# Mixture-of-experts stages unrolled with all weights loaded at once, and a rearranged preparation of the second attention

## The chip, the cores and the metric

One NeuronCore of a Trainium2 chip runs the whole program. The metric is the device time of one execution in microseconds (us); the profile adds one execution with every instruction's times.

## The reference

`x` is (2, 1024, 128) float32. Four residual steps follow one another, each on a layer norm of `x`:

```
x = x + attention_a(layernorm(x))   # 16 heads of 8, rotary, causal
x = x + ffn(layernorm(x))
x = x + attention_b(layernorm(x))   # 16 heads of 64, biases, rotary, not causal; weights bfloat16
x = x + ffn(layernorm(x))           # the same weights as before

def ffn(x):                          # 2 shared and 8 routed experts, hidden width 256
    logits = x @ router_w.T + expert_bias
    rw, sel = top_k(logits, 2); rw = softmax(rw)
    combine = einsum("tk,tke->te", rw, one_hot(sel, 8))
    out = sum over e of combine[:, e] * ((silu(x @ w1[e].T) * (x @ w3[e].T)) @ w2[e].T)
    return out + sum over shared i of the same without a weight
```

Every expert is computed for all 2048 tokens; the routing weight of an unchosen expert is zero.

## The kernel before

Everything stays on chip between the steps: `X` holds the tokens in rows, `xh` and `xl` the transposed layer norm as a high and a low part, so that a float32 product is three matmuls (high x low, low x high, high x high). PSUM is one tile `PS` of 8 banks. Each stage is a block in which every engine has its own list of instructions; engines meet only by semaphores, and all of them meet where a block ends. The stages are `attention_a`, `experts` (e1), `attention_b`, `experts` (e2); each begins with `layernorm_transposed`, beside which loads and first preparations run (`prepare`).

**`experts`.** 10 experts (first the two shared), 4 column tiles of 512 tokens each: 40 quarters n, and 80 half steps w (a quarter has two halves of the hidden width). `up(w)` is six matmuls into banks w%2 and 2+w%2, ScalarE makes `sl` by Silu, VectorE multiplies it with the other bank to `G` (`gate`), ScalarE copies the high part `Gh` (`high`), VectorE subtracts the low part `Gl` (`low`), and `down(n)` is six matmuls into bank 4+n%2. VectorE multiplies that with the routing weights `cw` into `tmp` (`weigh`, L961), and GpSimd adds `tmp` to the accumulator `acc` (L857). TensorE runs three w ahead. The loop body is two experts; it stands three times (first, a loop over the middle ones, last: `each_pair`).

Weights: SP loads one expert into `raw[j]` (two buffers, L831), GpSimd splits it into `wh[j]` and `wl[j]` (`split`, L792 and L794), and only then the next load of that buffer is issued. Routing: TensorE makes the logits after `up` of w=2 (L899, L900); VectorE does the 19 small steps `route(s)`, two per w from w=1 to 7 and again from w=9; ScalarE takes one exponential between (L938), a change of its function table. After the last step TensorE transposes the result into bank 7 and VectorE copies it to `cT` at w=15 (L1024). SP stores `cT` to memory (L835) and reads back, for each routed expert, its 2048 weights into all 128 partitions: 1 MB into `cw[j]` (two buffers, L838), each issued when the buffer's last user is done. For the shared experts `cw` is filled with ones (L845). At the end TensorE transposes `acc` when all 40 additions are done (L915), and VectorE adds it to `X` (L1035).

**`attention_b`.** After the layer norm a block prepares. TensorE multiplies the tokens by the value weights, 16 tiles of 128 tokens, each 1024 wide: a bias matmul (a row of ones times `brow`, L1213) and two more per half (L1214, L1215), in three pairs of banks. ScalarE evacuates each tile (L1224) into one of four buffers `vp` (the two probability buffers and the two output buffers), SP stores it to `v_b` in memory (L1187). Between the first tiles TensorE makes the eight projections of the first pair of heads (`project`, L1114 and L1115), one bank for all, VectorE rotates each (`rotate`, L1129), and GpSimd builds the high and low parts (`make_parts`: L1141, L1144, L1146), first for queries, then for keys. After store 13 SP issues six copies (`load_qk`, L1085 and L1086) that bring head 0's parts to their place; then stores 14 and 15, and waits for all stores. VectorE adds the output bias `bob` to `X` (L1240).

Then the pairs of heads: scores (L193, L195), maximum (L233), exponential (L239), transposes of the probabilities (L207), their parts (L253, L259), values (L224), for each of 16 query tiles k. In the first pair SP starts with `load_v` (L1089) and head 1's `load_qk`; GpSimd starts with splitting the values (L1096, L1098), copies `Wo` to float32 (L1273), and stages weights and biases of the next pair (L1135, L1136). TensorE makes the next pair's projections between its score and transpose instructions, one per k, from k=0.

## Time and profile before

| what | value |
|---|---|
| median of 3 runs | 1661.32 us (1657.39 to 1661.92) |
| the profiled execution | 1660.0 us |
| its span, first to last instruction | 1658.1 us |
| mean granted TensorE clock | 0.963 |
| busy share TensorE / VectorE / ScalarE / GpSimd | 91% / 82% / 60% / 31% |
| e1, from its first matmul to its last addition | 365.0 to 557.2 us |
| preparation block of the second attention | 572.3 to 615.0 us |
| e2, likewise | 1459.4 to 1652.4 us |

The profile is read by stretches: what counts is where TensorE rests, and what its releaser waited for. In rows of the timeline the columns are start in us, length in us, engine, line, operation, out<-in, count, and in brackets the idle time before it and what ended it; PEld is the weight load of a matmul, SPq the issue of a DMA. Matmuls overlap, so their spacing and not their length gives the pace. L and a number is a line of the kernel before.

### The profile page before, as it was taken

The page shows a single profiled execution, that of the slowest core. Times are in us where ns is not written, and L with a number is a line of the kernel's source. Part 1 is how long each engine was busy: PE and PEld are TensorE (multiplying, and loading weights), DVE is VectorE, ACT ScalarE, POOL GpSimd, SP SyncE. Part 2 cuts the span into 40 slices and gives each one's busy share as a digit, 9 for nine tenths or more (in the row PEclk, how much of TensorE's full clock was granted, in tenths as well). Part 3 has the DMA queues.
Part 4 walks back from the last instruction along what each step waited for, and adds up shares of the span by engine and source line. Part 5 has one row for each costly group of instructions (what it writes and reads, how often), then busy time and mean ns, then how long its engine had stood idle before and what let it go on. Part 6 is the DMA issues. An engine that isn't in the chain of part 4 may idle for free. (4 is left out here: it accounts for less than half of the span.)

```text
span 1658.1 us, 26399 instructions
## 1 busy us (share of the span) xinstructions
PE 1513.3 (91%) x8338; PEld 1205.7 (73%) x8338; DVE 1361.2 (82%) x2224; ACT 996.5 (60%) x1704; POOL 506.7 (31%) x478
## 2 busy tenths in 40 slices
PE   5699999969899668999999999999999999687997
PEld 4355556547688447888888888888888888575886
DVE  7867677558689728999999999999999999766886
ACT  5256555635455246777777777777777777443553
POOL 4111212122454233322333223333223330113543
PEclk9899999979899788999999999999999999888999
DMA  4500010000454282234422334322344223002522
GB/s 141 155 20 20 20 35 5 1 30 7 98 83 84 109 263 53 66 76 89 89 58 53 79 76 89 78 54 58 76 89 89 53 54 71 20 10 72 79 88 58
DMA packets 82584, 113.82 MB, mean 69 GB/s; under 512 B 6881, under 2 KB 61153, under 8 KB 82402
## 3 DMA queue, kind: packets, MB, share of 16 engines
q1 hardware_dynamic: 82530, 113.12, 28.9%
q8 instruction: 31, 0.51, 0.1%
q14 instruction: 23, 0.19, 0.0%
HBM read 46.86 MB, written 15.86 MB: 38 GB/s over the span
## 5 line engine op out<-in xcount | busy, mean ns | idle before, releaser
L253 ACT ACTIVATE ab_PTh<-PS 128x512 fp32r<-128x512 f32 x512 | 278.6, 596 | 212.3 <-PE PS L207 212.2
L259 DVE TENSOR_TENSOR ab_PTl<-PS,ab_PTh 128x512 fp32r<-128x512 f32 x512 | 329.4, 685 | 30.3 <-ACT ab_PTh L253 19.8
L233 DVE TENSOR_REDUCE ab_nmax<-PS 128x1 f32<-128x1024 f32 x256 | 311.1, 1215 | 30.3 <-PE PS L195 30.3
L239 ACT ACTIVATE ab_probs<-PS,ab_nmax 128x1024 f32<-128x1024 f32 x256 | 287.1, 1122 | 2.3 <-DVE ab_nmax L233 2.3
L207 PE MATMUL PS<-ident,ab_probs 128*128 128x128 f32 x2048 | 266.5, 273 | 0.1
L207 PEld LDWEIGHTS PS<-ident,ab_probs 128*128 128x128 f32 x2048 | 237.8, 141 | 27.8 <-issue 1.3
L193 PE MATMUL PS<-ab_K,ab_QS 128*128 128x512 f32 x512 | 223.5, 437 | 13.7 <-PEq L1174 12.6
L705 DVE TENSOR_REDUCE pa_NMP<-PS 128x4 f32<-128x512 f32 x288 | 176.4, 684 | 51.4 <-PE PS L585 50.6
L195 PE MATMUL PS<-ab_K,ab_QS 128*128 128x512 f32 x512 | 202.0, 395 | 0.0
L224 PE MATMUL PS<-ab_PTl,ab_V 128*128 128x512 f32 x512 | 201.8, 394 | 0.0
L224 PE MATMUL PS<-ab_PTh,ab_V 128*128 128x512 f32 x512 | 200.4, 391 | 0.8 <-ACT ab_OT L269 0.8
L676 ACT ACTIVATE ca_PT<-PS 128x1024 f32<-128x1024 f32 (+1 forms) x192 | 149.1, 810 | 83.5 <-PE PS L616 81.7
L1141 POOL TENSOR_TENSOR ab_T<-ab_T 128x1024 f32<-128x1024 f32 x32 | 78.8, 2461 | 391.9 <-DVE ab_T L1129 391.9
L923 ACT ACTIVATE e_sl<-PS 128x512 f32<-128x512 f32 x160 | 95.8, 599 | 161.0 <-PE PS L877 161.0
L947 DVE TENSOR_TENSOR e_G<-e_sl,PS 128x512 f32<-128x512 f32 x160 | 109.2, 682 | 54.6 <-ACT e_sl L923 53.4
L875 PE MATMUL PS<-xl,e_wh 128*128 128x512 f32 x320 | 131.0, 409 | 23.3 <-DVE e_G L947 19.3
L951 DVE TENSOR_TENSOR e_Gl<-e_G,e_Gh 128x512 fp32r<-128x512 f32 x160 | 144.9, 906 | 0.2
L857 POOL TENSOR_TENSOR e_acc<-e_acc,e_tmp 128x512 f32<-128x512 f32 x72 | 94.5, 1314 | 139.4 <-DVE e_tmp L961 139.4
L876 PE MATMUL PS<-xh,e_wl 128*128 128x512 f32 x320 | 128.7, 402 | 0.0
L877 PE MATMUL PS<-xh,e_wh 128*128 128x512 f32 x320 | 128.6, 402 | 0.0
L689 POOL TENSOR_SCALAR_AFFINE_SELECT ca_PT<-ca_PT 128x256 f32<-128x256 f32 x128 | 52.2, 408 | 242.4 <-ACT ca_PT L676 240.3
L193 PEld LDWEIGHTS PS<-ab_K,ab_QS 128*128 128x128 f32 x512 | 97.4, 190 | 25.2 <-issue 12.9
(191 smaller groups left out, 2654.6 us busy)
## 6 DMA issues: line engine op xcount, KB each, us to landing
e_cw<-cw SPq DMA_DIRECT2D x16, 1024.0 KB, 16.0
ab_K<-ab_rh SPq DMA_DIRECT2D x64, 256.0 KB, 5.1
ab_K<-ab_T SPq DMA_DIRECT2D x64, 256.0 KB, 5.1
ab_QS<-ab_rh SPq DMA_DIRECT2D x32, 256.0 KB, 2.9
ab_QS<-ab_T SPq DMA_DIRECT2D x32, 256.0 KB, 3.7
ab_VS<-v_b SPq DMA_DIRECT2D x16, 512.0 KB, 3.9
e_raw<-in_f_w SPq DMA_DIRECT2D x20, 384.0 KB, 15.7
v_b<-ab_probs SPq DMA_DIRECT2D x8, 512.0 KB, 2.7
```

The costliest lines, as they stand in the source:

```text
L193: ins = nc.tensor.matmul(out, q, K1[j][:, h * C:h * C + n], start=True, stop=causal and not last)
L195: ins = nc.tensor.matmul(out, q, K2[j][:, h * C:h * C + n], start=False, stop=True)
L207: ins = nc.tensor.transpose(PS[:, TB[m % PL0], (kt - a) * P:(kt - a + 1) * P], prob[k % 2][:, kt * P:(kt + 1) * P], ident[:, :])
L224: ins = nc.tensor.matmul(PS[0:vm, 6, q0:C], V[j][:, kt, :], part[:, kt, q0:C], start=kt == 0 and part is PTh[g], stop=kt == nk - 1 and par ...
L233: nc.vector.tensor_reduce(nmax[:, k % 4:k % 4 + 1], src, AX.X, ALU.max, negate=True).then_inc(A.max_ready, 1)
L239: nc.scalar.activation(prob[k % 2][:, 0:w], flat(bank(k))[:, 0:w], ACT.Exp, bias=nmax[:, k % 4:k % 4 + 1], scale=1.0, **kw).then_inc(A.p_r ...
L253: nc.scalar.activation(part(k, PTh, a, b), src(m, a, b), ACT.Copy).then_inc(A.ph_ready, 1)
L259: nc.vector.tensor_tensor(part(k, PTl, a, b), src(m, a, b), part(k, PTh, a, b), ALU.subtract).then_inc(A.pl_ready, 1)
L676: nc.scalar.activation(PT[t % NPB][:, :, off:C], PS[:, bk:bk + 2, off:C], ACT.Exp).then_inc(p_ready, 1)
L705: nc.vector.tensor_reduce(NMP[G % 2][:, :, qt, kt:kt + 1], o4, AX.X, ALU.max, negate=True).then_inc(m_free, 1)
L875: nc.tensor.matmul(PS[:, bk, :], wh[j][:, cs], xl[:, x], start=True, stop=False)
L951: nc.vector.tensor_tensor(Gl[w % 4][:, :], G[w % 4][:, :], Gh[w % 4][:, :], ALU.subtract).then_inc(gl_ready, 1)
```

## The change

In `experts` the loops are gone: all 80 w and 40 n are written out. All ten experts' weights have a place of their own in `W`, loaded beside the layer norm; `wh` and `wl` have three buffers. The shared experts' results go straight into the accumulator `Y` on VectorE (`take`), routed ones through four `tmp`. Routing takes three steps per w; the transposed weights go through bank 0 before `up(14)`, which waits for the copy; `cT` is copied at w=11. All eight `cw` loads are issued in a row, under four semaphores (experts 0; 1; 2 to 4; 5 to 7). The final transposes go tile by tile.

In `attention_b` the value bias leaves the matmuls: as the probabilities of a row sum to one, its product with `Wo` is added to `X` once (16 small matmuls, `ob_ready`, `ob_sum`). Projections alternate between banks 6 and 7. VectorE instead of GpSimd makes the first pair's key parts. GpSimd issues head 0's six copies under the semaphore `qk_first`, stages the second pair's weights and copies `Wo32` in the preparation block. Value tiles 12 and 13 go to `T1` instead of the probability buffers, and the block no longer waits for the last stores; each later user waits for those of its buffer.

```diff
+    NW, NQ = 8 * NX, 4 * NX
+    SH = 2
+    AHEAD, GBUF, WBUF = 3, 4, 3
...
+        W = sb("W", [P, NX, WC], f32)
...
+        cw_part = lambda e: min(e, 1 + (e + 1) // 3)
...
+        def split(pool, i):
+            j = i % WBUF
+            pool.wait_ge(w_ld[min(i, 2)], 16 if i < 2 else 16 * (NX - 2))
+            if i >= WBUF:
+                pool.wait_ge(y_done, 4 * (i - WBUF) + 4)
+            nc.gpsimd.tensor_copy(wh[j][:, :], W[:, i, :]).then_inc(w_hi, 1)
+            pool.wait_ge(w_hi, i + 1)
+            nc.gpsimd.tensor_tensor(wl[j][:, :], W[:, i, :], wh[j][:, :], ALU.subtract).then_inc(w_ready, 1)
...
+                for i in range(1, NX):
+                    sp.dma_start(W[:, i, :], d["f_w"][i]).then_inc(w_ld[min(i, 2)], 16)
...
-                for j in range(2):
-                    e = i * 2 + j
-                    sp.wait_ge(w_ready, e + 1)
-                    sp.dma_start(raw[j][:, :], d["f_w"][e + 2]).then_inc(w_ld[j], 16)
-                    if first and j == 0:
-                        sp.wait_ge(cT_ready, 1)
-                        sp.dma_start(cw_dram.rearrange("t e p -> (t e) p"), cT[:, :]).then_inc(cw_st, 16)
-                        sp.wait_ge(cw_st, 16)
-                    sp.wait_ge(tmp_ready, e * 4 + 4)
-                    sp.dma_start(cw[j][:, :].rearrange("p (t q) -> p t q", q=P),
-                                 cw_dram[:, e, :].unsqueeze(0).broadcast_to([P, NT, P])).then_inc(cw_ld[j], 16)
...
+            sp.wait_ge(cT_ready, 1)
+            sp.dma_start(cw_dram.rearrange("t e p -> (t e) p"), cT[:, :]).then_inc(cw_st, 16)
+            sp.wait_ge(cw_st, 16)
+            for i in range(NE):
+                sp.dma_start(cw[:, i, :].rearrange("p (t q) -> p t q", q=P),
+                             cw_dram[:, i, :].unsqueeze(0).broadcast_to([P, NT, P])).then_inc(cw_ld[cw_part(i)], 16)
...
+            split(pool, 2)
+            split(pool, 3)
+            for n in range(4 * SH, NQ):
+                y = Y[:, n % 4 * C:(n % 4 + 1) * C]
+                pool.wait_ge(y_taken, n + 1)
+                if n >= 4 * SH + 4:
+                    pool.wait_ge(y_out, n - 4 * SH - 3)
+                nc.gpsimd.tensor_tensor(y, y, tmp[n % 4][:, :], ALU.add).then_inc(y_out, 1)
+                if n % 4 == 0 and n // 4 + 2 < NX:
+                    split(pool, n // 4 + 2)
...
+                if w == TURN:
+                    pe.wait_ge(routed, CMB + 1)
+                    nc.tensor.transpose(PS[:, hh, 0:P], flat(cmb), ident[:, :]).then_inc(cmb_tr, 1)
+                    pe.wait_ge(cT_ready, 1)
...
+            up(0)
+            up(1)
+            pe.wait_ge(r_split, 2)
...
+            for w in range(2, AHEAD):
+                up(w)
+            for n in range(NQ):
+                for w in (2 * n + AHEAD, 2 * n + AHEAD + 1):
+                    if w < NW:
+                        up(w)
+                down(n)
+            for t in range(4):
+                pe.wait_ge(y_out, NQ - 4 * SH - 3 + t)
+                for a in range(4):
+                    col = t * C + a * P
+                    ins = nc.tensor.transpose(PS[:, t, a * P:(a + 1) * P], Y[:, col:col + P], ident[:, :])
+                ins.then_inc(tr, 1)
...
+                if w == 6:
+                    act.wait_ge(routed, DIF + 1)
+                    nc.scalar.activation(e, dif, ACT.Exp).then_inc(exp_ready, 1)
...
+            def take(n):
+                x, t = n // 4, n % 4
+                y, o = Y[:, t * C:(t + 1) * C], PS[:, 4 + n % 2, :]
+                dve.wait_ge(y_done, n + 1)
+                if x == 0:
+                    ins = nc.vector.tensor_copy(y, o)
+                elif x < SH:
+                    dve.wait_ge(y_taken, n - 3)
+                    ins = tt(y, y, o, ALU.add)
+                else:
+                    if t == 0:
+                        e = x - SH
+                        dve.wait_ge(cw_ld[cw_part(e)], 16 * sum(cw_part(i) == cw_part(e) for i in range(NE)))
+                    if n >= 4 * SH + 4:
+                        dve.wait_ge(y_out, n - 4 * SH - 3)
+                    ins = tt(tmp[n % 4][:, :], o, cw[:, x - SH, t * C:(t + 1) * C], ALU.mult)
+                ins.then_inc(y_taken, 1)
...
+            gate(0)
+            for w in range(NW):
+                if w + 1 < NW:
+                    gate(w + 1)
+                low(w)
+                if w >= 3 and w % 2 == 1:
+                    take((w - 3) // 2)
+                if 1 <= w <= 5:
+                    for s in range(3 * w - 3, min(3 * w, DIF + 1)):
+                        route(s)
+                if w in (7, 8):
+                    for s in range(13 + 3 * (w - 7), 16 + 3 * (w - 7)):
+                        route(s)
+                if w == TURN - 3:
+                    dve.wait_ge(cmb_tr, 1)
+                    nc.vector.tensor_copy(cT[:, :], PS[:, TURN % 2, 0:P]).then_inc(cT_ready, 1)
+            take(NQ - 1)
...
+        add = Wo32[:, HB - 1, :]
+        vp = [A.prob[0], A.prob[1], A.OT[0][:, :], A.OT[1][:, :], T1[0][:, :], T1[1][:, :]]
+        buf = [0, 1, 2, 3] * 3 + [4, 5, 2, 3]
+        uses = lambda i, t: sum(x == i for x in buf[:t])
...
+            def store(eng, t):
+                b, kt = t // QT, t % QT
+                eng.wait_ge(out, t + 1)
+                eng.dma_start(v_dram[b, kt].rearrange("p h c -> p (h c)"), vp[buf[t]]).then_inc(st[buf[t]], 16)
...
+                load_qk(nc.gpsimd, 0, 0, qk_first)
+                pool.wait_ge(r_free, 9)
+                stage_weights(pool, 1)
+                pool.wait_ge(ob_sum, 2)
+                nc.gpsimd.tensor_copy(Wo32[:, :, :], Wo[:, :, :]).then_inc(wo_ready, 1)
...
+                project(pe, 0, 0, 6)
+                project(pe, 0, 1, 7)
+                pe.wait_ge(w_ready, 1)
+                for i in range(2 * NT):
+                    half(i // 2, i % 2)
+                    if i < 6:
+                        project(pe, 0, i + 2, 6 + i % 2)
+                pe.wait_ge(r_free, 8 + 1)
+                pe.wait_ge(ld, 48)
+                for h in range(HB):
+                    ins = nc.tensor.matmul(PS[:, 6, 0:E], bvt[:, h:h + 1].broadcast_to([DB, P]), Wo[0:DB, h, :],
+                                           start=h == 0, stop=h == HB - 1)
+                ins.then_inc(ob_ready, 1)
...
+                    if uses(buf[t], t):
+                        act.wait_ge(st[buf[t]], 16 * uses(buf[t], t))
+                    if buf[t] == 4:
+                        act.wait_ge(parts_ready, 2)
+                    nc.scalar.activation(vp[buf[t]], flat(PS[:, 2 * (t % NB):2 * (t % NB) + 2, :]),
...
+                dve.wait_ge(r_free, 9)
+                nc.vector.tensor_tensor(T1[1][:, :], T1[1][:, :], T2[1][:, :], ALU.add).then_inc(k_done, 1)
+                dve.wait_ge(k_done, 1)
+                nc.vector.tensor_copy(rh[1][:, :], T1[1][:, :]).then_inc(k_done, 1)
+                dve.wait_ge(k_done, 2)
+                nc.vector.tensor_tensor(rl[1][:, :], T1[1][:, :], rh[1][:, :], ALU.subtract).then_inc(parts_ready, 1)
+                dve.wait_ge(parts_done, 2)
+                nc.vector.memset(A.rsum[:, 0, 4:5], 0.0).then_inc(parts_done, 2)
+                dve.wait_ge(ob_ready, 1)
+                nc.vector.tensor_tensor(add, PS[:, 6, 0:E], bob[:, :], ALU.add).then_inc(ob_sum, 1)
+                dve.wait_ge(ob_sum, 1)
+                nc.vector.tensor_tensor(X[:, :, :], X[:, :, :], add.unsqueeze(1).broadcast_to([P, NT, E]),
+                                        ALU.add).then_inc(ob_sum, 1)
...
+            for i in range(4):
+                sp.wait_ge(st[i], 32)
             load_v(sp, 0)
             load_qk(sp, 1, 0)
+            for i in range(6):
+                sp.wait_ge(st[i], 16 * uses(i, NT))
...
-            pool.wait_ge(ld, 48)
-            nc.gpsimd.tensor_copy(Wo32[:, :, :], Wo[:, :, :]).then_inc(wo_ready, 1)
```

## Rows read from the trace of the kernel before

**Rows 1.** the page's first part: engine, busy us (share of the span), instructions.

```profile
PE 1513.3 (91%) x8338; PEld 1205.7 (73%) x8338; DVE 1361.2 (82%) x2224; ACT 996.5 (60%) x1704; POOL 506.7 (31%) x478
```

**Rows 2.** e1 by stretches: length, busy PE, PEld, DVE, ACT, POOL; PEclk, DMA share, GB/s.

```profile
365.00:557.30 192.30, 177.65 (x769) 143.74 (x769) 152.03 (x225) 93.99 (x164) 78.71 (x58) 0.95 0.32 61
...
460.00:540.00 80.00, 80.00 (x353) 65.80 (x352) 71.74 (x99) 43.36 (x78) 40.32 (x30) 1.00 0.47 84
```

**Rows 3.** the timeline of VectorE in e1 and in e2.

```profile
427.16 0.69 DVE L961 TENSOR_TENSOR e_tmp<-PS,e_cw 128x512 f32<-128x512 f32 x1 [10.14 <-DMA e_cw<-cw]
...
1520.36 0.69 DVE L961 TENSOR_TENSOR e_tmp<-PS,e_cw 128x512 f32<-128x512 f32 x1 [9.97 <-DMA e_cw<-cw]
```

**Rows 4.** the timeline of TensorE in e1: last matmuls of quarters 9 and 10.

```profile
420.04 0.39 PE L891 MATMUL PS<-e_Gh,e_wh 128*128 128x512 f32 x1
...
435.08 0.40 PE L891 MATMUL PS<-e_Gh,e_wh 128*128 128x512 f32 x1
```

**Rows 5.** the timeline around routing and the cw loads, e1 and e2.

```profile
391.25 1.28 ACT L938 ACT_TABLE_LOAD   x1
...
409.30 0.28 DVE L1024 COPY e_cT<-PS 128x128 f32<-128x128 f32 x1
...
411.17 0.38 SPq L838 DMA_DIRECT2D e_cw<-cw  x1
...
416.33 2.82 SPq L838 DMA_DIRECT2D e_cw<-cw  x1
...
1504.53 0.38 SPq L838 DMA_DIRECT2D e_cw<-cw  x1
...
1508.99 2.55 SPq L838 DMA_DIRECT2D e_cw<-cw  x1
```

**Rows 6.** DMA issues (KB, us to landing): 441:457.5, 412:438.5, 1505.5:1532.6, whole page.

```profile
e_cw<-cw SPq DMA_DIRECT2D x1, 1024.0 KB, 15.2
...
e_cw<-cw SPq DMA_DIRECT2D x1, 1024.0 KB, 22.1
...
e_cw<-cw SPq DMA_DIRECT2D x1, 1024.0 KB, 23.9
...
ab_VS<-v_b SPq DMA_DIRECT2D x16, 512.0 KB, 3.9
```

**Rows 7.** the timeline of VectorE where e1 and e2 end.

```profile
554.75 2.48 DVE L1035 TENSOR_TENSOR X<-X,PS 128x512 f32<-128x512 f32 x4 [2.09 <-PE PS L915]
...
1651.73 0.69 DVE L1035 TENSOR_TENSOR X<-X,PS 128x512 f32<-128x512 f32 x1 [0.17 <-PE PS L915]
```

**Rows 8.** busy time by stretches in the second attention's preparation.

```profile
578.00:588.00 10.00, 9.23 (x36) 6.14 (x35) 5.89 (x7) 3.69 (x5) 7.43 (x4) 1.00 0.39 157
588.00:604.00 16.00, 14.51 (x65) 11.67 (x63) 0.50 (x1) 11.93 (x12) 6.19 (x3) 1.00 0.97 375
604.00:612.00 8.00, 0.00 (x0) 0.00 (x0) 0.00 (x0) 0.00 (x0) 0.00 (x0) 0.74 0.97 219
```

**Rows 9.** the timeline in that preparation.

```profile
586.22 2.28 DVE L1240 TENSOR_TENSOR X<-X,ab_bob 128x2048 f32<-128x2048 f32 x1
...
592.04 2.40 POOL L1146 TENSOR_TENSOR ab_T<-ab_T,ab_rh 128x1024 fp32r<-128x1024 f32 x1
...
601.26 0.52 SPq L1085 DMA_DIRECT2D ab_QS<-ab_rh  x1
...
607.59 2.62 SPq L1187 DMA_DIRECT2D v_b<-ab_OT  x2
```

**Rows 10.** the timeline where the pairs of heads start.

```profile
615.07 0.76 PE L193 MATMUL PS<-ab_K,ab_QS 128*128 128x512 f32 x1 [12.55 <-PEq L1174]
...
619.66 0.50 PE L193 MATMUL PS<-ab_K,ab_QS 128*128 128x512 f32 x1 [1.13 <-ACT ab_probs L239]
...
623.67 1.89 POOL L1273 CAST ab_Wo<-ab_Wo 128x2048 f32<-128x2048 bf16 x1
...
626.30 0.79 PE L1114 MATMUL PS<-xl,ab_Wst 128*128 128x512 f32 x1 [5.44 <-POOL ab_bst L1136]
```

328 lines of the change are left out of this document (119 added, 209 removed).

## The prediction

> **What bounds the kernel now.** I read the page's busy times first: TensorE works 1513.3 us of the 1658.1, so only what lets it stand still can be won [rows 1]. Then the time by stretches. In the middle of an expert stage TensorE never rests: 353 matmuls in 80 us, 0.2266 us each, so a quarter of an expert (18 matmuls: steps w and w+1 up, one down) takes 4.08 us; the whole first stage holds 40 such quarters (163.2 us) and takes 192.3 [rows 2]. Its waits, then, are the thing. The largest is VectorE's, 10.14 us and 9.97 us in the two stages, for the first tile of routing weights `cw` [rows 3]; TensorE runs dry behind it: the quarter that ends with it takes 435.08 - 420.04 = 15.04 us, 10.96 too many [rows 4]. In the second attention the stretch from the layer norm to the first transposes has TensorE idle again [rows 8 to 10]. Both places are what the change touches.
>
> **Experts: what goes.** The stop at quarter 8 may go: 11.0 us in the first stage, about 12.3 in the second (same idle time, more of it at the half clock). The tail shrinks: after the last accumulation 16 transposes precede VectorE's four additions of 2.48 us in all [rows 7]; now three groups are done as they come and only the last one is behind, so three of four additions, 1.8 us, leave the end of each stage. Loops go: some 0.4 us by a few quarters that last 4.2 instead of 4.08; nothing more, since TensorE is full. Expert weights all start early: ten loads before the stage, none needed before quarter 6 but the first two; hidden. Steady quarters keep their 18 matmuls, 4.08 us.
>
> **Experts: the first eight quarters.** Routing now takes three steps per w instead of two on VectorE. Two 0.6 us passes, half a 0.6 us take and three steps of 0.32 make 2.5 us per w against TensorE's 2.04, in seven of the w. ScalarE's exponential, with a table load of 1.28 us before and another after it [rows 5], waits for VectorE at the same time. `up(14)` now also waits for the copy of the transposed weights. I put quarter 8 at 2.6 us later than now, between 0 and 5. This costs nothing if something later waits anyway, and it does:
>
> **Experts: the `cw` loads.** Before, the copy `cT` was at w=15 and began at 409.30, 1.87 us before the first `cw` load's issue [rows 5]. It moves to w=11: four w of 2.04, 8.2 us, less the 2 us that VectorE has lost by then: 6.2 us earlier, so the first load is issued at 411.2 - 6.2 = 405.0 and, in the second stage, at 1504.5 - 6.2 = 1498.3. Then all eight, 1 MB each, queue up on SP at once, and quarter 16 (expert 4) waits for the semaphore of three loads: it cannot start before the FIFTH load has landed. Quarter 12 needs the second, quarter 28 the eighth.
>
> What does a load cost with others behind it? Alone it lands 15.2 us after its issue. Where two were queued, in each stage once, the second landed 22.1 us after 416.33, 27.3 us after the first one's issue, and 23.9 after 1508.99, 28.4 us after the first one's issue [rows 6]. The first of each pair landed after 16.0 and 15.8 us (427.16 and 1520.36, [rows 3]), so the second added 11.3 and 12.6. A third to fifth load therefore add between 11.3 and 15.2 us; I take the middles, 13.2 in the first stage and 13.9 in the second. Queued loads hardly overlap: the mean is the same as alone within a sixth.
>
> The fifth load lands at 405.0 + 27.3 + 3 x 13.2 = 471.9, and 1498.3 + 28.4 + 3 x 13.9 = 1568.4. Quarter 16's multiplication would be due at 417.0 (427.16 less the idle 10.14, [rows 3]) + 2.6 + 8 x 4.08 = 452.3. VectorE stands for 20 us, in front of the gates that feed TensorE. From there the stage is today's from quarter 8 on with eight quarters fewer: today 557.23 - 427.16 = 130.1 us remain; after, 130.1 - 32.6 - 1.8 - 0.4 = 95.3, which ends it at 567.2, 10.0 us later than now. Second stage: 1652.42 (0.69 after 1651.73, [rows 7]) - 1520.36 = 132.1 remain; 132.1 - 32.6 - 1.8 - 0.2 = 97.5; 1568.4 + 97.5 = 1665.9, 13.5 later. By then loads six to eight have landed: about 512 against a need near 524. The first load lands near 421, quarter 8 wants it near 420: hidden by what follows.
>
> Bounds, first and second stage together (today's end = 0): with 11.3 us a load, 23.5 - 6 x 2.25 = +10; with three further loads as slow as alone, 23.5 + 6 + 4 = +33; if no quarter waits, -22.3 (below).
>
> **Second attention: values.** 32 bias matmuls go, 7.3 us of TensorE, and two PSUM banks take turns in the projections. That alone gives nothing: a value tile of 512 KB is stored at 375 GB/s with the DMA engines 0.97 busy, 1.37 us a tile, which is also today's pace [rows 8]. TensorE (4 x 0.2266 = 0.91) and ScalarE (1.03) now run ahead until the buffers are full. But before 588 the DMA share was 0.39: stores back to back can begin at about 584 instead. The projections end near 582.5 instead of 586.3, the key parts move from GpSimd to VectorE (three passes of 1.2 us, half the 2.28 us of the addition over 2048 columns in [rows 9], against some 8 on GpSimd), so both parts are ready near 587 instead of 594.4, and GpSimd issues its six loads then instead of SP at 601.3. These 1.5 MB need 7 us at the 219 GB/s of 604 to 612, and still share the engines with the stores. Twelve stores after 585.1 plus the loads: 585.1 + 16.4 + 7 = 608.5, landed 609.8. ScalarE's last tile waits for the store of tile 11: 605.4.
>
> By the Trainium skill (DMA: Bandwidth & Descriptors, "Issuing engines are not separate DMA queues") transfers from different engines end up on the same 16 DMA engines, and a second issuer saves only issue time; the share of 0.97 agrees [rows 8]. If instead they were separate, 7 us less would stand in front of the last store.
>
> The block ends later than its stores demand, though: the new bias sum needs TensorE's last tile (about 602), 16 small matmuls (1.8), an addition over 2048 columns (2.3) that used to lie under the values, and GpSimd's copy of `Wo32` (1.89), with 0.2 between each: 608.8. Plus 0.5 to pass the block: first scores at 609.3, against 615.07 [rows 10]; 5.8 us won. Today the same moment waits for the last two stores, issued at 607.6 behind the six loads [rows 9].
>
> **Second attention: first pair.** Today the third scores start 4.6 us after the first ones, at 619.66, their four matmuls take some 1.7 at the half clock, and the projection and the transposes behind it could start at 621.4. They start at 626.30, since the projection waits 5.4 us for GpSimd to stage the next pair's weights and bias, behind the split of values and the `Wo32` copy [rows 10]. Copy and staging are now done before. 4.9 us won. The next thing that could be late are the second head's loads, landing about 620: just before the second rotation wants them. Later pairs are unchanged. Together 5.8 + 4.9 = 10.7 us. Bounds: 0 (GpSimd's issues and the longer chain eat it) to -15 (the chain is overlapped, too).
>
> **Sum.** 10.0 + 13.5 - 10.7 = +12.8 us on the profiled execution's 1660.0, so 1672.8. Its own time is 1.3 below the median of the three runs, 1661.3; on that scale 1674.
>
> **Rivals.**
> First, the other side, faster: queued `cw` loads run faster than alone. It decides from 9.5 us a load (47.3 us for five: 405.0 to 452.3); under that no quarter waits. For it: a value load of 512-byte packets like these, half as large, lands in 3.9 us [rows 6], so packets of this size can be far quicker. Against: all `cw` loads read the same few rows for every partition, and the two pairs gained no more than 11.3. Then the stages give 11.0 - 2.6 + 1.8 + 0.4 = 10.6 and 12.3 - 2.6 + 1.8 + 0.2 = 11.7, with the attention 33.0: 1661.3 - 33.0 = 1628. Between lie loads of 10 to 11 us, 1635 to 1660.
> The Trainium skill (DMA: Bandwidth & Descriptors, "Bandwidth") gives 6.15 us for a load of 1 MB. By that, this rival is the case; here the same size took 15.2 us [rows 6], and the row decides.
> Second: attention wins nothing, as GpSimd issues slowly and VectorE's longer preparation holds the block: 1674 + 10.7 = 1685.
> Third: the change does not do what it says, as the third semaphore is met early. It counts three whole loads, so no.
>
> **Chances.** Forecast 0.55 (1662 to 1688), fast loads 0.18, in between 0.13, attention without gain 0.14. Range 1627 to 1688: it takes in the fast loads. 0.3%, some 5 us, is what a measurement of this kernel can tell. Faster 0.31 (the fast loads, most of the cases in between, a little of the forecast), within 0.13, slower 0.56 (most of the forecast, and the attention without gain).
>
> **What would show it.** VectorE's longest wait for `cw` is 17 to 26 us, once per stage, at quarter 16, none at 8 beyond 2 us; stages last about 202 and 206 us; first `cw` issue near stage start + 40; fifth landing 66 us later. First scores some 37 us after the preparation block's start (43 now), the projection 6.3 after them. It is wrong if five loads take under 50 us, or if the late wait is GpSimd's.

## The result and the profile after

The changed kernel takes 1635.55 us (median of 4 runs, 1635.32 to 1637.67), the kernel before beside it 1659.36: a ratio of 0.9851, interval 0.9837 to 0.9866, so 24.7 us faster. The prediction said 1674, slower. The profiled span is 1633.3 us against 1658.1. One execution of a later variant took 8386 us instead of some 1637; a slow one like it is left out of every comparison.

The page's first part and its line on the `cw` loads (issuer, count, KB each, median us from issue to landing):

```profile
PE 1504.4 (92%) x8322; PEld 1198.5 (73%) x8322; DVE 1360.1 (83%) x2228; ACT 995.3 (61%) x1704; POOL 478.7 (29%) x458
...
e_cw<-cw SPq DMA_DIRECT2D x16, 1024.0 KB, 24.7
```

TensorE is busy 8.9 us less than in [rows 1], of which 7.3 are the 32 bias matmuls; the other 16 us of the gain are time in which it no longer stands. The 24.7 us to landing look like a loss beside the 15.2 of [rows 6] and are none: each load now waits in the queue behind the ones before it. What counts is when it lands.

I split both executions where VectorE begins a layer norm; the last stretch ends with the program:

| stretch, us | before | after | change |
|---|---|---|---|
| start to the layer norm of e1 | 347.6 | 348.5 | +0.9 |
| e1 with its layer norm | 210.0 | 200.0 | -10.0 |
| second attention with its layer norm | 884.2 | 873.4 | -10.8 |
| e2 with its layer norm | 216.4 | 211.5 | -4.9 |

The first expert stage by stretches (length, busy PE, PEld, DVE, ACT, POOL; granted clock, DMA share, GB/s) and its last addition. It starts at 365.7:

```profile
365.00:549.00 184.00, 176.89 (x769) 143.77 (x769) 148.62 (x229) 94.37 (x165) 66.67 (x48) 0.97 0.22 47
```

```profile
547.47 0.69 DVE L1019 TENSOR_TENSOR X<-X,PS 128x512 f32<-128x512 f32 x1 [0.31 <-PE PS L898]
```

TensorE does its 177 us of work in 184 instead of 192.3 [rows 2]. Where it still rests stands in VectorE's timeline, its multiplications with `cw`, first for quarter 8 and then for quarter 16, in e1 and in e2:

```profile
420.25 0.69 DVE L992 TENSOR_TENSOR e_tmp<-PS,e_cw 128x512 f32<-128x512 f32 x1 [0.26 <-DMA e_cw<-cw]
...
454.87 0.69 DVE L992 TENSOR_TENSOR e_tmp<-PS,e_cw 128x512 f32<-128x512 f32 x1 [1.85 <-issue]
...
1497.32 0.69 DVE L992 TENSOR_TENSOR e_tmp<-PS,e_cw 128x512 f32<-128x512 f32 x1 [3.69 <-DMA e_cw<-cw]
...
1534.36 0.69 DVE L992 TENSOR_TENSOR e_tmp<-PS,e_cw 128x512 f32<-128x512 f32 x1 [5.66 <-issue]
```

The waits of 10.14 and 9.97 us of [rows 3] have become 0.26 and 3.69. The wait predicted at quarter 16, 20 us, is there, but 1.85 and 5.66 long. It is put down to "issue", though it is a wait for the loads: VectorE's waiting instruction starts at 451.97, while the subtraction before it has yet to run (452.35), and so the profile counts the wait with that one. Such a row has to be read beside the landings. The multiplication starts 0.08 us after the fifth load landed at 454.8 (the increments of its semaphore in the trace; 1534.3 in e2). GpSimd's last addition before that was over at 451.3, so it was not GpSimd that VectorE waited for. Counted from the first issue, the first seven loads landed after, in us (loads 3 to 5 share a semaphore and so do 6 to 8, so that 3, 4, 6 and 7 are read from the 16th and 32nd increment of theirs, which is rough):

| load | 1 | 2 | 3 | 4 | 5 | 6 | 7 |
|---|---|---|---|---|---|---|---|
| e1 (first issue 405.62) | 14.5 | 24.8 | 32.9 | 41.4 | 49.2 | 57.9 | 66.9 |
| e2 (first issue 1481.47) | 15.8 | 26.2 | 33.6 | 42.6 | 52.8 | 61.5 | 71.0 |
| predicted for e1 | 16.0 | 27.3 | 40.5 | 53.7 | 66.9 | | |

SyncE's timeline, the store of `cT` and the eight issues:

```profile
404.07 0.33 SPq L823 DMA_DIRECT2D cw<-e_cT  x1
405.62 60.11 SPq L826 DMA_DIRECT2D e_cw<-cw  x8
```

Issuing takes SyncE 60 us: the first issue takes 0.38 us, the second 4.4, the third 12.0 and each of the others 7.6 to 9.9, about as long as a load. So SyncE is held up by the loads ahead; nothing else of the stage stands behind it.

The second attention, the timeline of several engines:

```profile
581.26 0.52 POOL L1083 DMA_DIRECT2D ab_K<-ab_T  x1
...
589.34 1.89 POOL L1193 CAST ab_Wo<-ab_Wo 128x2048 f32<-128x2048 bf16 x1 [6.82 <-DVE X L1252]
...
595.32 1.02 ACT L1229 ACTIVATE ab_OT<-PS 128x1024 f32<-128x1024 f32 x1 [10.04 <-DMA v_b<-ab_OT]
...
598.37 0.76 PE L193 MATMUL PS<-ab_K,ab_QS 128*128 128x512 f32 x1 [11.75 <-PEq L1170]
...
605.36 0.42 PE L1114 MATMUL PS<-xl,ab_Wst 128*128 128x512 f32 x1
```

The block starts at 563.1 (before: 572.5). Its first scores come 35.2 us later (before 42.5) and the next pair's first projection 7.0 after them (before 11.2), with no wait for GpSimd where [rows 10] has 5.44 us. `Wo32` is copied by 591.2, so the end of the block is not its doing: ScalarE's tile 14 stood 10.04 us for the store of tile 10.

By stretches, before GpSimd's issues and from them on (columns as above):

```profile
563.00:577.00 14.00, 13.86 (x51) 11.17 (x51) 10.15 (x14) 6.94 (x8) 6.93 (x3) 0.82 0.43 171
577.00:597.00 20.00, 9.03 (x47) 5.96 (x45) 3.83 (x5) 8.36 (x9) 5.83 (x9) 0.79 1.01 316
```

From 577 to 597 the DMA engines are full, as in [rows 8], but this stretch now holds the six loads of head 0 as well, for which the kernel before needed the time after 601 [rows 9].

### The profile page after: what moved, and what is told of

Its sections match the earlier page's. It is cut to its first block and busy times, and to the rows that moved or that the text cites. A ratio compares the mean times of both kernels' runs of the same rounds, so it can differ in the third digit from the quotient of the medians.

```text
span 1633.3 us, 26215 instructions
## 1 busy us (share of the span) xinstructions
PE 1504.4 (92%) x8322; PEld 1198.5 (73%) x8322; DVE 1360.1 (83%) x2228; ACT 995.3 (61%) x1704; POOL 478.7 (29%) x458
## 3 DMA queue, kind: packets, MB, share of 16 engines
q1 hardware_dynamic: 82128, 111.55, 27.4%
## 5 line engine op out<-in xcount | busy, mean ns | idle before, releaser
L193 PE MATMUL PS<-ab_K,ab_QS 128*128 128x512 f32 x512 | 223.6, 437 | 14.0 <-PEq L1170 11.7
L1141 POOL TENSOR_TENSOR ab_T<-ab_T 128x1024 f32<-128x1024 f32 x31 | 74.5, 2403 | 385.0 <-DVE ab_T L1129 385.0
L997 DVE TENSOR_TENSOR e_Gl<-e_G,e_Gh 128x512 fp32r<-128x512 f32 x160 | 138.7, 867 | 0.2
L838 POOL TENSOR_TENSOR e_Y<-e_Y,e_tmp 128x512 f32<-128x512 f32 x64 | 84.1, 1314 | 175.1 <-DVE e_tmp L992 175.1
L193 PEld LDWEIGHTS PS<-ab_K,ab_QS 128*128 128x128 f32 x512 | 97.4, 190 | 25.5 <-issue 11.9
## 6 DMA issues: line engine op xcount, KB each, us to landing
e_cw<-cw SPq DMA_DIRECT2D x16, 1024.0 KB, 24.7
```

Source lines behind the costliest of these rows:

```text
L193: ins = nc.tensor.matmul(out, q, K1[j][:, h * C:h * C + n], start=True, stop=causal and not last)
L997: tt(Gl[w % GBUF][:, :], G[w % GBUF][:, :], Gh[w % GBUF][:, :], ALU.subtract).then_inc(gl_ready, 1)
```

## The experiments

Two theories on the loads at first. A: loads of shared rows (rows that all 128 partitions read) that are queued are quicker than the same loads one by one. B: the changed kernel's were quicker because no weight load runs between them. And C, the prediction's own: every further load costs about as much as one alone.

**Loads by themselves.** A kernel that does nothing but loads, all issued by SyncE:

```diff
+ for k in (1, 2, 3, 5, 8):      # k loads queued, then all waited for
+     for i in range(k):
+         sp.dma_start(cw[:, i], one[:, i, :].unsqueeze(0).broadcast_to([P, NT, P]))
+ for k in (1, 2, 8):            # each partition has rows of its own
+     sp.dma_start(cw[:, i], own[:, :, i, :])
+ five loads, all of one[:, 0, :]
+ load, weights (384 KB), load, weights
+ a load of own rows (half and whole) and a shared one behind it
```

> Nothing of the reference is computed: x is copied to the output, and beside it stand groups of DMAs, each group waited for before the next is issued, the whole list twice. A group of k loads fills k tiles of 1 MB from the shared rows, with the access pattern of the cw loads. Theory A (a queue of such loads is quicker than the loads one by one, because nothing stands idle between them): 1 load 14 to 15 us, 2 loads 24 to 25, 3 loads 33, 5 loads 49 to 50, 8 loads 75, as in the changed kernel; nothing else of that kernel is needed for it. Theory B (the queued loads are quick because no weight loads run between them any more): the same times for the shared loads, but the pair with two weight loads of 384 KB between them takes 3 to 4 us more than the pair alone. Theory C (what the prediction took: about 13.5 us for each further load, set by the reads of shared rows; the changed kernel's loads were quicker for another reason): 2 loads 27 to 28, 5 loads 68 to 72, 8 loads 108 to 112. The same 1 MB from rows of each partition's own, in packets of the same 512 bytes: A and C say 6 to 7 us for one load (the shared rows are what is slow), and were it the number of packets, 14 to 15 as well. Five loads that all read one expert's row: if several loads are quicker because they read different rows, these five take 70 us; if not, 50.

Busy time by stretches (length, VectorE, GpSimd; clock, DMA share, GB/s): one shared load, two, five; then one load of own rows, eight; then five times the same expert's rows:

```profile
30.50:45.20 14.70, 0.00 (x0) 0.00 (x0) 1.00 0.35 71
45.20:70.00 24.80, 0.00 (x0) 0.00 (x0) 1.00 0.48 85
103.20:152.10 48.90, 0.00 (x0) 0.00 (x0) 1.00 0.56 107
233.10:238.70 5.60, 0.00 (x0) 0.00 (x0) 1.00 0.69 187
247.90:278.80 30.90, 0.00 (x0) 0.00 (x0) 1.00 1.10 271
278.80:349.70 70.90, 0.00 (x0) 0.00 (x0) 1.00 0.44 74
```

Counted from a group's first issue to the next group's:

| us, first and second repetition | 1 | 2 | 3 | 5 | 8 |
|---|---|---|---|---|---|
| different experts' rows | 14.7 / 15.2 | 24.8 / 25.9 | 33.1 / 34.2 | 49.0 / 49.4 | 81.0 / 75.2 |
| the same expert's rows | | | | 70.9 / 68.1 | |
| own rows | 5.6 / 5.6 | 9.2 / 9.2 | | | 30.9 / 30.8 |
| pair with two weight loads | | 28.7 / 28.2 | | | |

The changed kernel's landings come out of this with nothing else of it present: A holds for loads of different rows, C falls. B holds for a part: two weight loads of 384 KB lengthen the pair's group by 2.3 to 3.9 us, and its second `cw` load lands 27.7 and 27.2 us after the first issue. In the kernel before a weight load stood in the same place, and the pairs landed after 27.3 and 28.4 [rows 6]: that is why they looked dearer than a pair alone. The third to fifth load add some 8 us each. And the last row of the fence says what a queue helps with: next to nothing, if the loads read the same rows, 14 us each against 15 alone. A load of own rows with a shared one behind it took 17.5 and 17.2 us together, 3 less than the two by themselves. The GB/s column says the same: 71 for one load, 107 for five of different rows, 74 for five of the same.

By the Trainium skill (DMA: Bandwidth & Descriptors, "Bandwidth") 1 MB loaded to 128 partitions takes 6.15 us, for DMAs issued from GpSimd and counted while the DMA engines are busy. The load of own rows, issued by SyncE, took 5.6 us, which roughly agrees; the load of shared rows took 9 us more than that figure.

**The parts of the change alone.** The changed `experts` with the old `attention_b`, and the other way round (whole functions exchanged).

> The changed expert stages with the attention block of the kernel before. The two profiles have the expert stages 9.8 and 5.0 us shorter, and the layernorm stretches ahead of them about as long. If the parts are independent, this kernel takes 1659.4 - 14.8 = 1644.6, within 2 us. If the attention block before needs something that the new experts disturb (or the other way round), it lies above 1648. By the prediction's own step (experts alone 23.5 slower) it would be 1683.

> The changed second attention with the expert stages of the kernel before. Prediction's step: 10.7 us faster, 1648.7; the two profiles, from the preparation block's start to the second projection, say 7.3 + 4.2 = 11.5 less, 1647.9, of which 3 us or so may be given back or added in the stages behind (the two spans differ by 24.8, the two expert stages by 14.8). If attention's gain were not real but an effect of the experts' end, this kernel takes 1656 or more.

Measured: 1652.62 us, ratio 0.9949 (0.9933 to 0.9966), and 1651.51, ratio 0.9947 (0.9925 to 0.9968), with 1661.37 for the kernel before: 8.8 and 9.9 us, which is 6 us less than both together gave in the first comparison (24.7) and 8 less than in its repetition below (26.3). The first lies above 1648, so the parts are not independent; the second missed its 1647.9 by 3.6 us. The same stretches as above say where ("both again" is that repetition):

| stretch, us | before | new experts | new attention | both | both again |
|---|---|---|---|---|---|
| e1 | 210.0 | 200.0 | 209.7 | 200.0 | 199.7 |
| second attention | 884.2 | 887.0 | 873.1 | 873.4 | 873.4 |
| e2 | 216.4 | 213.9 | 214.3 | 211.5 | 213.3 |

Attention gains 11.1 us beside the old experts and 13.6 beside the new: with the new experts the old attention takes 2.8 us more, 2.5 of them from its preparation block's start to the next pair's first projection (56.2 us against 53.8), which waited 6.5 us for GpSimd (5.44 in [rows 10]). Why it does so stays open. Of e2 I can say less: the same code took 211.5 and 213.3 us in two executions, and the old e2 216.4 and 214.3. So each part is worth about half the gain; of the missing 6 to 8 us some 3 are placed, and the rest is not explained; these kernels' executions spread over 4 to 10 us. Nothing supports the prediction's +23.5 for the experts.

**One load at a time.**

```diff
                 sp.dma_start(cw[:, i, :]..., cw_dram[:, i, :]...).then_inc(cw_ld[cw_part(i)], 16)
+                sp.wait_ge(cw_ld[cw_part(i)], ...)     # its landing
```

> The changed kernel, except that SyncE waits for each cw load to land before it issues the next, so that no two are queued. Theory A (a queue is quicker than single loads): each load takes 14 to 16 us, the fifth lands 72 to 78 us after the first issue instead of 49.2, at about 480, against a due time of 452 to 454; VectorE waits 23 to 27 us for it in the first stage, some 27 in the second with its later start, the eighth load (needed at about 524) lands at 525 to 530 and hardly costs; the time is 1635.6 + 50 = 1680 to 1690, near what was predicted for the change. Theory B (it was the weight loads between them): each load 8 to 10 us also one by one, and the time stays within 1635 to 1640.

1688.65 us, ratio 1.0161 (1.0141 to 1.0181): 53 us slower than the changed kernel, within what theory A gave. SyncE's and VectorE's timelines in e1:

```profile
404.99 104.26 SPq L826 DMA_DIRECT2D e_cw<-cw  x8
```

```profile
479.05 0.69 DVE L993 TENSOR_TENSOR e_tmp<-PS,e_cw 128x512 f32<-128x512 f32 x1 [26.70 <-issue]
```

The fifth load landed at 479.0, 74.0 us after the first issue; e1 is 26.8 us longer than in the changed kernel and e2 26.7. The whole difference stands in this one wait of each stage, as the prediction had placed it. B alone is out: no weight load runs here either.

**Eight loads of one expert's rows, queued.**

```diff
-                             cw_dram[:, i, :].unsqueeze(0)...
+                             cw_dram[:, 0, :].unsqueeze(0)...
```

> The changed kernel, except that all eight cw loads read the first routed expert's rows (every expert then gets that one's weights; the work is the same in kind and amount). By theory E, the queue gives nothing if the loads read the same rows: five such loads took 70.9 us alone. So the fifth lands 68 to 73 us after the first issue, as the prediction priced it, at 474 to 478 in the first stage, TensorE stands 20 to 25 us at quarter 16 of each stage, and the time is 1677 to 1685. If the depth of the queue is what counts and not the rows, it stays at 1635.

1675.28 us, ratio 1.0092 (1.0061 to 1.0124), 1.7 us under the expected lower end. VectorE's and SyncE's timelines:

```profile
473.78 0.69 DVE L992 TENSOR_TENSOR e_tmp<-PS,e_cw 128x512 f32<-128x512 f32 x1 [21.48 <-issue]
```

```profile
404.93 83.26 SPq L826 DMA_DIRECT2D e_cw<-cw  x8
```

The fifth landed 68.8 us after the first issue (73.7 in e2) and TensorE's longest quarter took 25.5 and 30.0 us instead of 4.08. This is the kernel that the prediction described, 1674 us, wait and all: against the kernel before, e1 is 10.6 us longer (220.6) and e2 15.1 (231.5), where the prediction had 10.0 and 13.5, and the second attention is 10.9 shorter (873.3), where it had 10.7. It differs from the changed one in nothing but the address that the loads read: what the prediction had wrong was the price of a queued load that reads other rows.

**Copies of the rows.** If shared rows are the price, copies should help. First each of c copies was read by 128/c neighbouring partitions, one DMA a copy.

```diff
+ for g in range(c):
+     sp.dma_start(tile[P // c * g : P // c * (g + 1)], own[g's copy].broadcast_to([P // c, NT, P]))
```

> Nothing of the reference is computed; x is copied to the output. As in the group of loads before, 1 MB tiles of 2048 packets of 512 bytes, but the rows of one expert stand in c copies, and each copy is read by 128/c partitions (one DMA a copy). Single loads with c = 1, 2, 4, 8, 16, then five loads together with c = 1, 2, 4, 8. Theory D (all partitions reading the same 16 rows is what makes a load slow, and queued loads gain only as they read different experts' rows; five loads of one row took 70.9 us, five of different rows 48.9): 14.7 us with one copy falls with the copies, to 9 to 10 with two, 6 to 7 with four, 5.6 with eight (the value measured for rows of each partition's own), and five loads together fall from 49 to about 35 with two copies and to 20 to 25 with four and eight. Rival (a broadcast read is slow for its access pattern in itself, not for the shared address): every c below 16 stays at 13 us or more. Issue time rival: each DMA costs SyncE 0.4 to 0.6 us, so eight copies of five loads cannot end before 16 to 24 us.

| us, two repetitions | c=1 | 2 | 4 | 8 | 16 |
|---|---|---|---|---|---|
| one load | 14.6 / 14.5 | 15.5 / 14.9 | 15.0 / 14.7 | 11.7 / 11.2 | 17.1 / 15.7 |
| five loads | 48.8 / 52.2 | 53.4 / 57.3 | 52.1 / 55.1 | 45.6 / 49.2 | |

A miss: two and four copies give nothing, eight little. I took the DMAs to stand side by side, but their copies are read one after the other: with four copies the increments of the load's semaphore come in four batches of 16, from 63.9, 67.0, 70.6 and 74.2 us on. So, next, neighbouring partitions read different copies within one DMA.

```diff
+ for g in range(P // c):
+     sp.dma_start(tile[c * g : c * (g + 1)], own[0:c])      # c partitions, c copies
+ five loads of the first expert's rows, each from another copy
```

> Nothing of the reference is computed; x is copied to the output. 1 MB tiles again. Copies laid out the other way: neighbouring partitions read different copies (one DMA for c partitions, with c = 16, 32, 64: eight, four and two DMAs a load), while in the runs before each DMA read one copy alone and took 11.2 to 15.5 us for eight copies and fewer. Theory E (within one DMA all 16 DMA engines work at the same place, so only different rows within a DMA help, or a DMA engine that has drifted into the next load): 5.6 to 7 us single with 16, 32 and 64 copies; five loads 20 to 25 us, SyncE's issue included. Two loads of the same expert's row 28 us and three 42, where two and three of different experts took 24.8 and 33.0. Five loads from five copies of the first expert's rows, 32 KB and 512 KB apart: 49 us, as five experts' rows that lie 512 bytes apart. Rival F (a read broadcast over partitions is slow by its form, whatever the address): the mixed loads are quick as well, since they have no broadcast, but five same rows from five different copies take 49 only by E; by F no better than 70, as the same row five times.

(The copies in fact lie 64 KB apart; taking neighbouring ones or every sixteenth gives 64 KB and 1 MB, not the 32 and 512 KB written there.) By stretches (columns as before): 16, 32 and 64 copies, five loads with 32; then the same row twice; five loads from five copies 64 KB apart, and 1 MB apart:

```profile
30.50:42.00 11.50, 0.00 (x0) 0.00 (x0) 1.00 0.85 91
42.10:49.00 6.90, 0.00 (x0) 0.00 (x0) 1.00 0.77 152
49.10:55.90 6.80, 0.00 (x0) 0.00 (x0) 1.00 0.77 154
104.00:130.50 26.50, 0.00 (x0) 0.00 (x0) 1.00 1.10 198
157.40:186.80 29.40, 0.00 (x0) 0.00 (x0) 1.00 0.36 71
229.40:291.70 62.30, 0.00 (x0) 0.00 (x0) 1.00 0.62 84
291.70:343.70 52.00, 0.00 (x0) 0.00 (x0) 1.00 0.53 101
```

and the single loads of before with two, four and eight copies in blocks:

```profile
45.00:60.50 15.50, 0.00 (x0) 0.00 (x0) 1.00 0.56 68
60.50:75.50 15.00, 0.00 (x0) 0.00 (x0) 1.00 0.62 70
75.50:87.20 11.70, 0.00 (x0) 0.00 (x0) 1.00 0.74 90
```

Four DMAs a load: 15.0 us with one copy for each DMA, 6.9 with 32 copies mixed. Two DMAs: 15.5 and 6.8. Eight DMAs: 11.7 and 11.5, no difference; 16 copies were to give 6 to 7, and missed. With eight small DMAs a load something else counts than the rows. Five mixed loads took 26.5 us with 32 copies and 26.8 with 64, a little over the 25 expected, but 48.1 and 52.7 with 16, no better than shared rows. One thing is not separated here: the two, four and eight copies in blocks lay 4, 2 and 1 MB apart, the mixed ones 64 KB, so that layout and distance changed together. The same row twice took 29.4 and 28.0 us, three times 42.6 and 40.9, where different rows took 25 and 34. Five queued loads of one expert's rows from copies 1 MB apart took 52.0 and 50.0, nearly as five experts' rows do, though they have the form and the length of the five that took 70.9: the address makes this difference. With copies 64 KB apart it was 62.3 and 64.9, so the distance counts too. Open stays whether a single load's 15 us are due to the shared rows or to the form of a read broadcast over partitions; the mixed loads lack both.

**Each load its own wait.** The wait of 1.85 and 5.66 us at quarter 16 is for the fifth load, where the third would do.

```diff
-        cw_part = lambda e: min(e, 1 + (e + 1) // 3)
+        cw_part = lambda e: e % 4
+                if i >= 4:                       # SyncE, before load i
+                    sp.wait_ge(cw_ld[i - 4], 16)
-                        dve.wait_ge(cw_ld[cw_part(e)], 16 * sum(...))
+                        dve.wait_ge(cw_ld[e % 4], 16 * (e // 4 + 1))
```

> The changed kernel with a wait for each cw load by itself, instead of one for the third, fourth and fifth together and one for the last three. In the changed kernel's profile TensorE stood 0.9 us at quarter 16 of the first stage and 4.4 us in the second, since the wait there is for the fifth load, while the load that it needs had landed 14 to 16 us before. My theory (these stalls are the whole cost of the shared wait): 5.3 us less, 1635.6 - 5.3 = 1630.3; the stall of 2.4 us for the first load in the second stage stays. Rival: the stall only moves to a later quarter, or SyncE's waits ahead of the fifth and further loads make them late, and the time stays within 1634 to 1637.

1628.01 us, ratio 0.9796 (0.9779 to 0.9814), 6.8 us under the changed kernel of the same session (1634.83): faster than both kernels. VectorE's timeline, quarter 16 in e1, quarters 8 and 16 in e2:

```profile
454.14 0.68 DVE L994 TENSOR_TENSOR e_tmp<-PS,e_cw 128x512 f32<-128x512 f32 x1
```

```profile
1495.04 0.69 DVE L994 TENSOR_TENSOR e_tmp<-PS,e_cw 128x512 f32<-128x512 f32 x1 [1.84 <-DMA e_cw<-cw]
...
1526.36 0.68 DVE L994 TENSOR_TENSOR e_tmp<-PS,e_cw 128x512 f32<-128x512 f32 x1
```

No wait is left but the one for the first load. In the unaltered kernel's second profile TensorE's quarters behind the shared wait lasted 5.09 and 8.59 us; here both last 4.08. That is 5.5 us, where I had expected 5.3. e1 takes 198.7 us (-1.0 against that profile) and e2 205.0 (-8.3): in e2 the quarter with the first load also lost only 0.6 us instead of 4.0, as this load landed 15.7 us after its issue and not 16.8. That second part is not the edit's doing, and the start of this execution, 2.9 us later than in the other, hides nearly as much again.

**The changed kernel again.**

> The changed kernel again, unaltered, beside the others on one chip. The two halves of the change alone gave 8.75 and 9.9 us against the median of their kernel before, both together 23.8 to 25.7. If that gap is a matter of the chip or of the execution, this run is at 1640 or more; if the halves help each other, 1635 to 1637 again, and a further look at the first pair of heads, which was 2.2 us longer with the new experts and the old attention, must show where.

1634.83 us, ratio 0.9835 (0.9815 to 0.9856). The gain is no matter of the chip; the profile's stretches stand in the table above.

**Who issues head 0's loads.**

```diff
                 for t in range(NT):
                     store(sp, t)
+                    if t == 13:
+                        load_qk(sp, 0, 0, qk_first)
-                load_qk(nc.gpsimd, 0, 0, qk_first)
```

> The changed kernel, but head 0's six loads of the second attention are issued by SyncE behind the store of value tile 13, as before the change, and not by GpSimd ahead of it. Theory (what counts is the order in which the 16 DMA engines get the work; they were busy all the time from 577 to 597): ScalarE's tiles 14 and 15 no longer wait for stores behind these loads and the block ends 3 to 5 us earlier, but the loads land later, near 600 to 602, so that the first scores come 2 to 4 us later: 1637.5 to 1640. Rival 1 (the software queue's share slows all transfers, 315 GB/s against 375 in the kernel before): the loads cost less from SyncE, first scores equal or up to 3 us earlier, 1632.5 to 1635.5. Rival 2 (the whole gain of the attention part lay in this move): 1643 or more.

1634.94 us, ratio 0.9838 (0.9820 to 0.9855): no change, and my theory of 2 to 4 us fails. SyncE's and TensorE's timelines:

```profile
594.80 1.24 SPq L1083 DMA_DIRECT2D ab_K<-ab_T  x1
```

```profile
600.72 0.80 PE L193 MATMUL PS<-ab_K,ab_QS 128*128 128x512 f32 x1 [12.02 <-DMA ab_K<-ab_T]
```

Counted from the instruction with which VectorE's layer norm starts to write the tokens (L118; 557.86 here, 555.30 in the changed kernel), the last copy is issued after 36.9 us, where GpSimd's came after 26.0. Yet the first scores come after 42.9 us, in the changed kernel after 43.1. In the changed kernel the copies go first and the scores wait for tile 15; here the stores go first and the scores wait for the copies. Both fit the reading that the first scores come when the 16 DMA engines have moved all of it. By the Trainium skill (DMA: Bandwidth & Descriptors, "Issuing engines are not separate DMA queues") a second issuer saves the issuing time alone; this run agrees, with 1634.94 us against 1634.83.

**Staging late again.**

```diff
-                pool.wait_ge(r_free, 9)           # preparation block
-                stage_weights(pool, 1)
-                pool.wait_ge(ob_sum, 2)
-                nc.gpsimd.tensor_copy(Wo32...)
+            (both behind split_v of the first pair, as before)
```

> The changed kernel, but GpSimd again copies Wo32 and stages the second pair's weights and bias behind the first split of values, as in the kernel before, and not during the value projections. Prediction's step: 4.9 us come back; the profiles said 4.2 (the first projection came 11.2 us after the first scores before and 7.0 after). So 1634.8 + 4.2 = 1639.0, within 1637.5 to 1640.5. If this wait was hidden by something else as well, 1634 to 1636.

1643.13 us, ratio 0.9895 (0.9868 to 0.9922): 8.3 us back, twice what I expected. TensorE's timeline, first scores and first projection, and GpSimd's:

```profile
597.95 0.76 PE L193 MATMUL PS<-ab_K,ab_QS 128*128 128x512 f32 x1 [12.30 <-PEq L1170]
...
612.92 0.79 PE L1114 MATMUL PS<-xl,ab_Wst 128*128 128x512 f32 x1 [7.38 <-POOL ab_bst L1136]
```

```profile
606.50 0.61 POOL L1093 CAST ab_V<-ab_VS 128x512 fp32r<-128x512 f32 x1 [25.71 <-DMA ab_VS<-v_b]
...
610.29 1.89 POOL L1286 CAST ab_Wo<-ab_Wo 128x2048 f32<-128x2048 bf16 x1
```

The first scores are as early as in the changed kernel, but the projection waits 7.38 us where it waited 5.44 before. GpSimd's chain hangs on the values' landing, not on the scores: the earlier the scores, the longer this wait. From the block's start to the projection it is 53.8 us before, 50.6 here and 42.2 with the whole change. The preparation's gain of 7.3 us thus reaches the end only with the staging moved; alone it would be worth 3.2.

**Four buffers for the values.**

```diff
-        buf = [0, 1, 2, 3] * 3 + [4, 5, 2, 3]
+        buf = [0, 1, 2, 3] * 4
-                act.wait_ge(st[i], 48)            # before the first exponential
+                act.wait_ge(st[i], 64)
```

> The changed kernel, but the value tiles use only the four buffers of before (two probability tiles, two output tiles) in turn: tiles 12 and 13 wait for the stores of tiles 8 and 9 instead of going to the first pass buffers, and ScalarE's first exponent waits for the stores of tiles 12 and 13. The stores are paced by the DMA engines (busy 1.0 from 577 to 597), so tiles 12 and 13 end later, but tile 15 is bound by the store of 11 in both. My theory: first scores unchanged (they wait for the loads and the block's end), the exponent 0 to 2 us later: 1634.8 to 1637. Rival: keeping the probabilities free is what lets the first pair begin early: 1639 or more.

1637.36 us (median of three executions), ratio 0.9861 (0.9829 to 0.9893), 2.5 above the changed kernel's 1634.83 and 0.4 above what I expected at most; the two ratios' intervals overlap. The attention stretch of the profile is 872.7 us, not longer than the 873.4 with six buffers, and e2 is 214.5, the longest of the 211.5 to 214.5 that e2 takes with shared waits. So the profile shows nothing in the place edited; that value tiles leave the probability buffers is worth nothing that I can see, and the rival's 1639 or more did not come.

## Why the prediction was wrong

- **What goes** held: the stops of 10.14 and 9.97 us at quarter 8 are 0.26 and 3.69 us long. Tail and loops gave what was said: 11.0 less 2.3 (quarter 8 later) less 0.9 (TensorE's quarter behind the late wait lasted 5.00 us) leaves 7.8 of e1's 10.0, so they gave 2.2, as forecast.
- **Quarter 8** was put 2.6 us later. In e1 VectorE was ready for its multiplication at 419.99 (420.25 less the idle 0.26) instead of 417.02, 2.3 later counted from the stage's start; in e2 3.0 later: right.
- **First issue** at 405.0: measured 405.62. In e2 it was put 38.9 us after the stage's start and came after 41.8. These 3 us are most of the wait of 3.69 us there, where at most 2 had been forecast; 2.2 of them passed between the store of `cT` and the first load (3.73 us, in e1 1.55), for a reason that stays open.
- **The failed step: the price of the third to fifth `cw` load**, 13.2 and 13.9 us. They took (454.8 - 430.4) / 3 = 8.1 and (1534.3 - 1507.7) / 3 = 8.9. The bounds given, 11.3 to 15.2, missed as well. They came from the pairs, as if the second load of a pair were the cheapest. Three things were wrong in that: the pairs held a weight load (by the loads alone the second `cw` load of such a pair lands after some 27.4 us, without weights after 24.8 to 25.9); a load further back in the queue costs less than the second one (14.7, then 10.1, 8.3 and some 8); and "hardly overlap" was concluded from two loads, where it is true only for loads of the same rows (each further one added 13.3 us on average in e1 and 14.4 in e2 of the run with one expert's rows). With these sizes the fifth load lands 17.7 and 17.3 us sooner than forecast, 15 of them by the third to fifth load and the rest by the first two, and the wait of 20 us becomes 1.85 in e1 and 5.66 in e2.
- **The mechanism at quarter 16** was right: the wait sits at the quarter and for the load that the prediction named, and with slow loads it costs what was said (1675.28 us with the same rows, against 1674).
- **The rival** "queued loads run faster" had the right side, but its threshold, 9.5 us a load, was not met: 9.8 in e1, 10.6 in e2. What came is the case in between (chance 0.13), for which the prediction gave 1635 to 1660; its own sign of being wrong, five loads in under 50 us, was met in e1 (49.2) and not in e2 (52.8). The rival's 1628 holds where no quarter waits for a late load, and the kernel with each load's own wait took 1628.01: e1 11.3 us shorter (forecast 10.6), e2 11.4 (11.7), attention 11.5 (10.7), and a start 2.8 us longer in the profile, so the terms were sound and the last digit is luck. The range, 1627 to 1688, holds the measured time. The case had less chance than its evidence bore: the value load of [rows 6] pointed to it, and the two pairs were taken as proof against.
- **Attention**: -10.7 forecast; -11.5 measured to the projection (7.3 + 4.2 against 5.8 + 4.9), -10.8 for the stretch. Within it the block's end was explained wrongly. `Wo32` was to end the chain at 36.3 us from the block's start, since TensorE's last tile was put near 602. It was over at 28.1: TensorE's tile 15 needs ScalarE to have evacuated tile 12, which goes to `T1` and waits for no store; only tiles 14 and 15 do. The end was set by tile 15, whose buffer came free 33.4 us from the block's start, where 32.9 had been worked out (605.4 less 572.5). In that working a value tile of 512 KB, 524,288 bytes, at 375 GB/s takes 1.40 us and not 1.37, 0.3 us over twelve stores.
- **Who is late next** in the first pair was not asked the other way round: the two gains were added as if each stood alone, and it is the staging that lets the first through (late staging costs 8.3, not 4.9).
- **Issue and counts**: that GpSimd's issues neither harm nor help is shown (1634.94 against 1634.83 us); that the third semaphore counts three loads is seen in the waits.

## What to carry to other kernels

Before a queued transfer is priced, look at which rows the loads in the queue read and what stands between them: a pair with a weight load in the middle priced the third to fifth load too high, and what the second load in a queue adds is no lower bound for the third. Where one semaphore covers several loads, the wait is for the last of them; a wait for each load gave 6.8 us here, some 5.5 of them by the edit. When a wait is shortened, ask what the next instruction hangs on: if on an event of its own, the gain stops there until that one is moved too.

## What the runs showed of the hardware

A load of 1 MB in 512-byte packets took 5.6 us from rows of each partition's own and 15 us when all 128 partitions read the same 16 rows (187 and 71 GB/s); queued by eight, 3.9 and 9.4 to 10.1 us each. Loads of the same rows gain next to nothing by a queue (five took 68 to 71 us, 14 each); different rows 512 bytes apart or copies 1 MB apart bring five loads to 49 to 52 us, copies 64 KB apart only to 62 to 65. Why the distance counts, no run shows. Splitting a load into DMAs that each read one copy does not help up to four copies (15 us), mixing 32 copies 64 KB apart within a DMA does (7 us), and with eight DMAs a load took 11.5 us either way. DMA engines that are "busy" by 0.85 moved 91 GB/s there, and by 0.77 moved 152: the busy share of small packets is no measure of what they move.
